# An attention and mixture-of-experts kernel on one core: slot comparisons in six pieces, five weight splits moved to earlier units, and expert tile 0 placed ahead of the last out-projection

### Which function is being tuned?

```python
# attention: 16 heads of 16, rotary factors indexed by head, causal, softmax times 256 ** -0.5
x = layernorm(x + (softmax(mask(q @ k.T)) * E ** -0.5 @ v) @ w_proj + b_proj)
# mixture of experts: 8 experts, the 2 likeliest of each token, inner width 512
logits = x @ router_w.T
top_w, top_i = top_k(softmax(logits), 2);  top_w = top_w / sum(top_w)
for e in range(8):
    h = silu(x @ ws[e, :512].T) * (x @ ws[e, 512:].T)
    out = out + combine[:, e:e + 1] * (h @ w2s[e].T)
x = layernorm(x + out)
```

### What does the change do?

- The comparisons of a batch, one 128x1024 instruction and eight of 128x128 that compared and multiplied at once, become six `tensor_tensor` instructions of 128x512 on 16-bit data: two make `A16`, two make `B16`, two multiply `B16` by the value. `route` now has parts 0 to 18, and the pieces stand in units (1,k), (2,k) and, for `ACC`, (3,6). The slot matmuls go from (2,0) to (3,5).
- The residual sum and the statistics of the out-projection (`post`) are two parts at different positions; the transposes of the normalised rows stand one position later.
- All squares come before step (1,2) and the scale is made there, not at (2,0). Splits start in (1,2): blocks 0 to 20 are split in ten units, (1,2) to (3,3), and 11 blocks remain for the end steps (16 before). GpSimd has 22 low parts instead of 15, VectorE 10 instead of 17.
- In the end steps the early table stands behind the pieces and the next output's normalisation (position (1,5) for (0,9)), and the slot matmuls at (1,5) for (1,3).
- Tile 0's rows are transposed and its `gate` is issued ahead of the last out-projection, whose halves stand inside tile 0. GpSimd picks two tiles per tile instead of fourteen at once, and the last batch's statistics come behind the gathers of tiles 3 and 4. The last batch's routing comes one tile later.

```diff
-        XT_AT = {(3, 6): 0, (3, 8): 1}
+        POST_AT = {(2, 8): (0, 0), (2, 9): (0, 1), (3, 2): (1, 0), (3, 3): (1, 1)}
+        XT_AT = {(3, 7): 0, (3, 9): 1}
-        SLOTS_AT = (2, 0)
+        LOGITS_AT, GATE_AT, RANKS_AT, SLOTS_AT = (0, 1), (0, 7), (0, 9), (3, 5)
+        SCALE_AT = (1, 2)
-        END_GATE_AT, END_RANKS_AT, END_COUNT_AT, END_SLOTS_AT, END_ROWS_AT = (0, 5), (0, 6), (0, 9), (1, 3), (0, 9)
+        END_GATE_AT, END_RANKS_AT, END_COUNT_AT, END_SLOTS_AT, END_ROWS_AT = (0, 5), (0, 6), (0, 9), (1, 5), (0, 9)
+        END_TABLE_AT = (1, 5)
...
-        POOL_LOW = {(2, 0): (0, 1), (2, 1): (2, 3), (2, 2): (4,), (2, 3): (6,), (3, 0): (8, 9), (3, 1): (10, 11), (3, 2): (12,), (3, 3): (14,),
-                    (4, 0): (16, 18), (4, 1): (22,)}
+        POOL_LOW = {(1, 2): (0, 1), (1, 3): (3,), (2, 0): (5, 6), (2, 1): (7, 8), (2, 2): (9, 10), (2, 3): (11,), (3, 0): (13, 14), (3, 1): (15, 16),
+                    (3, 2): (17, 18), (3, 3): (19,), (4, 0): (21, 23), (4, 1): (25, 26, 27)}
...
             pool.wait_ge(s["ST"], NU * NTG)
             for j in range(TRIO):
                 gather(j)
-            for h in range(2):
-                inverse_std(B - 1, h)
-                normal_rows(B - 1, h)
-            for j in range(TRIO, NEARLY):
-                pick(j)
             for j in range(NTILES):
                 n = j + TRIO
+                for m in (TRIO + 2 * j, TRIO + 2 * j + 1):
+                    if m < NEARLY:
+                        pick(m)
...
                 if j:
                     add_result(j - 1)
+                if j < 2:
+                    inverse_std(B - 1, j)
+                    normal_rows(B - 1, j)
...
-                elif part == 11:
-                    dve.tensor_tensor(A16[:, :, :], jidx.unsqueeze(1).broadcast_to([P, TT * TOPK, P]),
-                                      S8[:, :, :].rearrange("p n k -> p (n k)").unsqueeze(2).broadcast_to([P, TT * TOPK, P]), ALU.is_equal)
-                elif part in (12, 13):
+                elif part in (11, 12, 13, 14):
+                    side, i = (part - 11) // 2, slice((part - 11) % 2 * TT, (part - 11) % 2 * TT + TT)
+                    last = dve.tensor_tensor((A16, B16)[side][:, i, :], COUNT[:, :].unsqueeze(1).broadcast_to([P, TT, P]),
+                                             PLACE[:, side, i].unsqueeze(2).broadcast_to([P, TT, P]), ALU.is_equal)
+                    done["equal", part] = mark(last)
+                elif part in (15, 16):
+                    i = slice((part - 15) * TT, (part - 14) * TT)
+                    settle(dve, s["dve"], done["equal", part - 2])
                     settle(dve, s["dve"], done["value"])
-                    column, value = (v[:, :, :].rearrange("p n k -> p (n k)") for v in (C8, V8))
-                    for i in range((part - 12) * TT, (part - 11) * TT):
-                        last = dve.tensor_scalar(B16[:, i, :], IO128[:, :], column[:, i:i + 1], value[:, i:i + 1], ALU.is_equal, ALU.mult)
-                    if part == 13:
+                    last = dve.tensor_tensor(B16[:, i, :], B16[:, i, :], VALUE[:, i].unsqueeze(2).broadcast_to([P, TT, P]), ALU.mult)
+                    if part == 16:
                         last.then_inc(s["ab"], 1)
...
+                    if (b, k) == SCALE_AT:
                         pe.wait_ge(s["sq"], KC * NX + 1)
-                        pe.wait_ge(s["Sf"], b * NG * NSG)
+                        pe.wait_ge(s["Sf"], (b * NG + k) * NSG)
                         mm(bank[0][:, 0:KC * NX], ONESF[:, :], SQ[:, :], start=True, stop=True).then_inc(s["sqp"], 1)
                         pe.wait_ge(s["f2"], 1)
...
-            for h in range(2):
-                ao_T(r, h, (s["nrm"], NU), TB[h])
-            for h in range(2):
-                out_proj(r, h, (s["atc"], r * 2 + h + 1), TB[h])
...
             rows_T(0)
+            for h in range(2):
+                ao_T(r, h, (s["nrm"], NU), TB[h])
             pe.wait_ge(s["lop"], len(POOL_UNITS))
             pe.wait_ge(s["lo"], NUNIT - len(POOL_UNITS))
...
                 if j + 1 < NTILES:
                     rows_T(j + 1)
+                if j == 0:
+                    out_proj(r, 0, (s["atc"], r * 2 + 1), TB[0])
                 up(j, e)
+                if j == 0:
+                    out_proj(r, 1, (s["atc"], r * 2 + 2), TB[1])
```

More of the change, by code:

```diff
@@ L650, in _ @@
                 step(0, k, False, False)
[L651 to L653 removed]
+            for b in range(1, B):
                 for k in range(NG):
[L655 removed]
+                    if (b, k) == SCALE_AT:
                         scales()
[L657 removed]
+                    step(b, k, routing=(b > 1))
             step(B, 0, False, False)
+            lows(B, 1)
             residual(B - 1)
[L661 removed]
             def pick(j):
@@ L1099, in _ @@
                 step(0, k, False, False)
-            for k in range(NG):
-                step(1, k, routing=False)
-            for b in range(2, B):
+            for b in range(1, B):
                 for k in range(NG):
-                    if (b, k) == (2, 0):
+                    if (b, k) == SCALE_AT:
                         dve.wait_ge(s["sqp"], 1)
@@ L1121, in _ @@
                 combine_weight(j)
+                if j == 0:
+                    for part in range(2):
+                        post(B - 1, 0, TB[0], part)
                 dve.wait_ge(f["sil"], j + 1)
@@ L1126, in _ @@
                 dve.scalar_tensor_tensor(HH, U, CW[:, :], SIL, ALU.mult, ALU.mult).then_inc(f["h"], 1)
+                if j == 0:
+                    for part in range(2):
+                        post(B - 1, 1, TB[1], part)
                 dve.wait_ge(f["th"], j + 1)
```

137 lines of the change are left out of this document (66 added, 71 removed), and 7 rows, old and new, of the table HIGH_AT.

### What does the profiler show before the change?

How to read it: one execution, slowest core, us unless ns; L and a number is a source line. 1 busy time by engine, 2 the same in 40 slices (tenths; PEclk the granted TensorE clock), 3 DMA queues, 4 the chain that set the end, 5 groups by cost and what they waited for, 6 DMA issues and landing times.

```text
span 530.9 us, 9268 instructions
## 1 busy us (share of the span) xinstructions
PE 443.5 (84%) x2920; PEld 270.0 (51%) x2920; DVE 310.0 (58%) x1108; ACT 273.5 (52%) x386; POOL 225.5 (42%) x314
## 2 busy tenths in 40 slices
PE   2999589899897899799926869999999999999900
PEld 1555224355553555355523547676676676676600
DVE  6275998787679887978687314564233233233224
ACT  0476349998766777667838214523333333333215
POOL 0000021113574486547644544445556556555322
PEclk9999759999999999999968889999999999999965
DMA  8278899222246224402411013433233233233154
GB/s 278 54 208 239 256 380 362 63 82 80 59 123 210 92 62 146 122 27 80 160 40 31 1 40 70 91 50 60 52 61 49 52 61 51 51 60 51 21 148 189
DMA packets 32976, 57.23 MB, mean 108 GB/s; under 512 B 5025, under 2 KB 23585, under 8 KB 31394
## 3 DMA queue, kind: packets, MB, share of 16 engines
q1 hardware_dynamic: 18306, 39.60, 23.4%
q0 software_dynamic: 7488, 10.27, 12.1%
q10 hardware_dynamic: 7136, 6.77, 4.1%
HBM read 38.64 MB, written 17.97 MB: 107 GB/s over the span
## 4 chain that ended last, share of the span: by engine, by line
PE 55%; DVE 22%; ACT 9%; DMA 5%; issue 5%; POOLq 1%; POOL 1%; SPq 1%; ACTq 0%; DVEq 0%
PE PS L1374 18%; PE PS L1401 12%; DVE PS L877 8%; PE PS L1206 5%; PE PS L1167 4%; PE PS L1393 3%; PE PS L1241 3%; PE PS L1188 2%; DVE B L981 2%; PE PS L416 2%; ACT PT L723 2%; PE PS L1366 2%; DMA qk_parts<-W 1%; DMA sum_rows<-PT,IDXA 1%; PE PS L1260 1%
## 5 line engine op out<-in xcount | busy, mean ns | idle before, releaser
L877 DVE CUSTOM_DVE_ANT_0 PS<-PS,CB 128x512 f32<-128x512 f32 (+3 forms) x256 | 120.4, 514 | 29.7 <-PE PS L1167 28.7
L1374 PE MATMUL PS<-W,PT 128*128 x468 | 114.8, 382 | 1.3 <-ACT PT L828 0.8
L723 ACT ACTIVATE PT<-PS 128x1024 f32<-128x1024 f32 x80 | 81.3, 1021 | 36.9 <-PE PS L1189 36.3
L683 POOL DMA_INDIRECT sum_rows<-PT,IDXA x39 | 62.1, 1591 | 74.4 <-ACT PT L839 70.5
L1167 PE MATMUL PS<-KQ 96*128 96x512 bf16 (+3 forms) x256 | 66.9, 327 | 20.2 <-DVE MX L877 14.2
L1126 DVE SCALAR_TENSOR_TENSOR PT<-PS,CW,PT 128x512 f32<-128x512 f32 x39 | 29.3, 751 | 77.8 <-ACT PT L832 67.4
L1374 PEld LDWEIGHTS PS<-W,PT 128*128 128x128 f16 x468 | 44.5, 98 | 40.0 <-issue 3.5
L1188 PE MATMUL PS<-KQ 104*128 104x512 bf16 (+3 forms) x256 | 61.0, 310 | 1.1 <-ACT PT L723 1.1
L828 ACT ACTIVATE PT<-PS 128x512 f16<-128x512 f16 x39 | 23.3, 598 | 70.5 <-PE PS L1366 68.9
L1130 DVE COPY PT<-PS 128x512 f32<-128x512 f32 x39 | 27.0, 692 | 53.0 <-PE PS L1393 53.0
L839 ACT ACTIVATE PT<-PS,WS 128x256 f32<-128x256 f32 x39 | 18.5, 474 | 72.9 <-PE PS L1401 72.9
(11 more groups left out here) (183 smaller groups left out, 739.2 us busy)
## 6 DMA issues: line engine op xcount, KB each, us to landing
W<-w1T SPq DMA_DIRECT2D x8, 1024.0 KB, 13.3
qk_parts<-W SPq DMA_DIRECT2D x32, 192.0 KB, 3.1
KQ<-qk_parts SPq DMA_DIRECT2D x32, 192.0 KB, 2.8
KQ<-qk_parts SPq DMA_DIRECT2D x64, 64.0 KB, 2.8
x_rows<-X1S ACTq DMA_DIRECT2D x4, 516.0 KB, 3.5
W<-xT SPq DMA_DIRECT2D x4, 512.0 KB, 6.5
KQ<-qk_parts SPq DMA_DIRECT2D x16, 128.0 KB, 2.7
sum_rows<-X ACTq DMA_DIRECT2D x4, 512.0 KB, 3.2
```

The lines of the kernel that those rows point to most:

```text
L683: pool.indirect_dma_start(acc_dram, bass.IndirectOffsetOnAxis(ap=IDXA[:, j, 0:1], axis=0), YS[j % TRIO], None, compute_op=ALU.add).then_in ...
L723: act.activation(PT[n][:, :], STb[slot_of(k, n)].rearrange("p a n -> p (a n)"), ACT.Exp).then_inc(s["exp"], 1)
L877: last = dve.tensor_tensor_reduce(src, src, maskS[:, TT * P - w:], 1.0, LOW, ALU.add, ALU.max, MX[p][:, h, i:i + 1])
L1374: last = mm(dst, XGT[j % TRIO][:, x_part, k, :], w1h[:, bass.ds(at, UNIT)], start=(k == x_part == w_part == 0), stop=(k == KC - 1 and x_pa ...
```

### How fast was the old version?

| | |
|---|---|
| time, median of 3 runs | 534.04 us (532.36 to 534.74) |
| the profiled execution's own time | 533.05 us |
| its span, first to last instruction | 530.9 us |
| busy PE / DVE / ACT / POOL | 443.5 / 310.0 / 273.5 / 225.5 us |
| mean granted TensorE clock | 0.936 |
| scores and attention steps (0,0) to (3,3) | up to 253.4 us |
| first expert tile begins | 297.4 us |

### What happened to the run time?

The edit saved 1.1% of the run time.

The changed kernel took 527.74 us (median of 4 runs, 527.25 to 528.36), the kernel before beside it 533.94 (4 runs, 532.36 to 534.74): a ratio of 0.9888 [0.9863, 0.9913]. The forecast was 528.0. The sum came out right, but three of its terms did not: squares and scale made the kernel late in another place and by other means than forecast, the steps behind them gave nothing where -2.8 was forecast, and the way to tile 1 became shorter by twice the term first tile.

A forecast was written before the change was run, and what follows sets the result against it. The prediction took ScalarE, VectorE or TensorE to bound each step, and GpSimd's queue to stall tile 3. Its terms, +5.1 - 2.8 - 2.3 - 6.2 + 1.1 = -5.1, took the profiled 533.05 to 528.0 us; range 521 to 535.

The forecast's parts named there:

- squares and scale: Steps (0,2) to (2,0): step (1,2) starts 6.1 us late, (2,0) gives 1.0 back; +5.1 us.
- first tile: From decode to tile 1: gate(0) at 289.6, out-projection inside tile 0, tile 1 at 299.8 instead of 302.14; -2.3 us.
- its own sign: At step (1,2): the forecast is wrong if this step, due to start near 124.4 instead of 118.34, is not late.
- Comparisons in six pieces: Steps (2,1) to (2,3), repeated in batch 3: VectorE's work spread, not smaller, a batch gains 1.4; -2.8 us (0 to -6).
- Blocks and end steps: End steps until the decode: GpSimd's tensor_tensor and residual sum block VectorE, 5.0 us taken; decode at 281.1 instead of 281.30.
- Late gather: Ahead of tile 3: gather 3 leaves GpSimd about 290, not 310.33, so TensorE's stall goes; -6.2 us.
- tile 7: Last routing's comparisons in tile 7: six pieces (4.5) for the 3.4 that just fitted in tile 6; +1.1 us.

The follow-up runs named there:

- experiment 3: The changed kernel with the squares, scale and all split tables of the kernel before (scale at (2,0)): 523.92 us, ratio 0.9785.
- experiment 7: The changed kernel with its early squares and scale, but the split tables of the kernel before: 530.5 us, ratio 0.9869.
- experiment 10: Repeat, beside the changed kernel on one chip, of the changed kernel with squares, scale and split tables of before: 524.7 us, ratio 0.9804.
- experiment 9: The changed kernel again, no edit, as yardstick for three others on one chip: 528.23 us, ratio 0.9872.
- kernel 11: The changed kernel with squares, scale, split tables and TensorE, ScalarE, VectorE order after attention of before, GpSimd's new order kept: 528.69 us, ratio 0.9867.
- experiment 2: The changed kernel with the order after attention of the kernel before on all four engines: 534.79 us, ratio 0.9981.
- experiment 4: The changed kernel with comparisons, positions, residual sum and statistics of the kernel before; early splits, scale and new end kept: 529.66 us, ratio 0.9881.
- experiment 8: The changed kernel with squares, scale and split tables of before, slot matmuls moved to (2,9), transposes to (3,6) and (3,8): 524.19 us, ratio 0.9765.
- experiment 12: The changed kernel with squares, scale and split tables of before, slot matmuls and their sum moved to (3,3): 525.83 us, ratio 0.9833.
- experiment 5: The kernel before with only GpSimd's order after attention changed: 528.62 us, ratio 0.9827.
- experiment 1: The kernel before with only the new end, the changed order after attention on all four engines: 526.32 us, ratio 0.9843.
- experiment 6: The kernel before with the new order after attention on TensorE, ScalarE and VectorE, GpSimd's old order kept: 537.86 us, ratio 1.0022.

### Why was the prediction right, and where it was not?

**Squares and scale, +5.1: near in size, by luck, and not in place.** The forecast had step (1,2) start 6.1 late and (2,0) give 1.0 back. By its own sign (wrong if step (1,2) is not late) this step failed: (1,2) started at 118.58 for 118.34. The four squares did not cost 4.1 ahead of it. The sixteenth ended at 121.21, 2.0 behind the twelfth of before (119.21), and with the scale the first scores of (1,2) came 3.8 late. Another 0.9 was lost behind them in the same step, in which the clock stood at half for some 3.4 us; the forecast had no term for that. The end of (1,3) came 4.6 late (149.38 for 144.77). Experiments 3, 7 and 10 show the cause: early squares and scale alone move the ratio from 0.9785 or 0.9804 to 0.9869, 3.5 to 4.5 us of 534, and experiments 9 and 10, side by side, give 3.5 for all the early work. By their profiles (1,2) is 6.2 longer (18.85 for 12.61), with its clock at 0.82 for 1.00, and (2,0) 0.7 shorter (13.68 for 14.38).

**Comparisons in six pieces, -2.8: a term was missing.** With the 1.0 that (2,0) was to give back, the forecast had -3.8 from the end of (1,3) to that of (3,3); measured was +0.1 (108.74 for 108.62). By the steps:
- (2,1) and (3,1) gave 2.75 and 2.73, each 0.4 more than forecast.
- (2,2) and (3,2) cost 0.28 and 0.24, where -0.1 was forecast. In kernel 11, without a half-clock stretch, they last 13.47 and 13.46: the pieces gave 1.3 there and the clock took 1.6, twice.
- (2,3) and (3,3) cost 1.98 and 1.96, forecast 1.0.
- (3,0) cost 1.16, forecast 0; 0.65 of it goes with a third half-clock stretch, since experiment 2, with the same instructions and the clock at full, takes 13.20 (experiment 9, with the stretch, 13.69).
- (2,0) gave nothing, forecast -1.0.

The term that failed is the one that was not there: some 3.8 us of low clock in (2,2), (3,2) and (3,0). Without it the changed kernel would be at -3.7, an estimate from these rows, next to the forecast's -3.8. That agreement is luck again in its parts: (x,1) and (x,2) would be 3.4 better than forecast, and (x,3), (2,0) and (3,0) 3.4 worse.

The 1.0 of (2,0) is there where the old comparisons are: 12.68 in experiment 4 for 13.71 before. The pieces take it back (13.69). In the same way the 2.0 of (2,3) has two parts: the changed split tables alone make it 13.02 for 12.03 (experiment 4), and the pieces add the 1.0 that was forecast (14.01). The parts depend on their order: the pieces alone give 13.52, the tables on top 14.01.

Of what (x,1) and (x,2) gain, the steps (x,3) and the next (x,0) hand back 2.5 (1.49 and 0.99 in kernel 11). That the slot matmuls' place is the cause was my theory, and it fell twice: with the clock at full in these four steps, experiments 8 and 12 take 52.97 (11.53, 13.47, 14.77, 13.20) and 53.16, not less than 51.91 (11.24, 13.47, 13.52, 13.68 in kernel 11). Why (x,3) is long is open.

**Blocks and end steps: right.** The decode ended 27.25 after the end of (3,3) for 27.91, -0.7 where -0.2 was forecast. The Trainium skill, "SBUF — State Buffer", section "Who interferes with whom", has a VectorE instruction with two SBUF inputs contend with a GpSimd instruction that reads SBUF. Here it waited for tensor_tensor (1.89 and 1.31 for 0.68); beside tensor_scalar it took 0.76 and 0.68 at one place and 1.08 at another, and never waited for its end.

**First tile, -2.3: mis-sized, and not the new order's gain.** Tile 0 started 8.1 sooner relative to (3,3), close to the forecast's 7.8. From there the forecast added 1.55 of low clock to 4.77 and 3.86, 10.2 in all; it took 8.3 (294.00 to 302.32). The low clock did cost what was charged. It stood at half until 297.0, and `gate` took 2.56 to the next transposes (294.00 to 296.56) for 1.30 before (297.37 to 298.67), these 0.42 for 0.22: 1.5 in all. The step that failed is the sum of 4.77 and 3.86, as if tile 0 and the out-projection were full work laid end to end. Less the clock they took 6.9 for 8.6: tile 0 alone has waits of TensorE in it (0.91 and 0.22 in experiment 11), which the out-projection's second half now fills, and the rest are durations that overlap at their ends. Measured is -4.5.

The forecast was also wrong about what brings this gain. Start of tile 1 behind the end of (3,3), by profile:

| | old order after attention | out-projection inside tile 0 |
|---|---|---|
| split tables of before | 48.75 (before), 50.1 (5), 49.8 (11) | 46.25 (1), 47.4 (6), 47.6 (7), 45.4 (10) |
| split tables of the change | 43.0 (2) | 44.2 (changed), 44.4 (9) |

Within a field the spread goes with the clock: `gate` of tile 0 took 1.47 in 10 and 2.74 in 7. With 16 blocks split in the end steps the new order gains 2.5 (experiment 1 against before) or 4.4 (10 against 11). With 11 the old order is at tile 1 5.7 sooner than before by itself, and the new order makes it 1.2 later. The traces show why: the new order puts the transposes of tile 0's rows first, TensorE waits 8.49 for their gather, and the attention output, written at 287.3, waits behind them. With the old order TensorE does those transposes and the out-projection in that time (286.39 to 294.2). So -4.5 is what fewer splits and the new order give together, and the splits alone would give more up to here. What the new first tile is worth in time in the changed kernel is not shown: no run has that kernel with the old first tile and GpSimd's new order. Where 16 blocks are left for the end steps it is 4.0 by the times of 10 and 11, with 1.0 of it from the last transposes, which the old order now makes wait.

**Late gather, -6.2, and tile 7, +1.1: right together.** Tile 3 begins 9.96 after tile 1 for 17.05, but the 0.87 of the last transposes now lies behind it: -6.2. Tile 7 took 6.16 (341.06 to 347.22); the tile that carried the decision's parts before took 5.74 by its trace, so the pieces added 0.4 and not 1.1. First tile and late gather are not a sum on the kernel before, though. From the end of (3,3) to the last tile it takes 240.1, with GpSimd's order alone 236.3, with the first tile alone 244.4, with both 231.4: the first tile loses 4.3 alone and gains 4.9 where the gather no longer waits. The times (1.0022 for the first tile alone, 0.9827 for GpSimd's order, 0.9843 for both) don't show that gain; their intervals, up to 0.7% each way, can't tell 4 us from none. Experiments 10 and 11, side by side, do.

Put together, +4.6 + 0.1 - 4.5 - 6.2 + 0.4 = -5.6, and the profiled executions differ by 5.5 (527.56 for 533.05). The forecast's -5.1 was near by luck, because its errors went opposite ways: the middle lost 3.9 more than it had, and the early work (1.5, counted to the end of (1,3)), the first tile (2.2) and tile 7 (0.7) cost that much less.
